# Expert stage of a routed graph network: tile loop unrolled, experts taken from packed words, GELU's bias read by a register

### What does this kernel compute?

```python
def ffn(x, enc_w, enc_b, sw_w, sw_b, w1, b1, w2, b2):    # E = 8, H = 384, R = 64
    xt = x.reshape(-1, d)
    x_enc = xt @ enc_w + enc_b
    route_prob = softmax(x_enc @ sw_w + sw_b, axis=-1)
    route_prob_max = max(route_prob, axis=-1)
    onehot = one_hot(argmax(route_prob, axis=-1), E)
    h = einsum('td,edr->ter', xt, w1) + b1[None]
    h = gelu(h, approximate=False) * onehot[..., None]
    out = einsum('ter,erd->td', h, w2) + onehot @ b2
    return out * route_prob_max[:, None]

x = x + gnn(layernorm(x), adj, ...)
x = x + ffn(layernorm(x), ...)
```

### What does the change do?

The pass over the tiles is unrolled on all engines. The experts of eight tiles are packed into one number, three bits each: VectorE multiplies the row of experts by place values, sums each eight and converts to integers. TensorE and ScalarE each read nine such words into registers once, and get a tile's expert by a shift and a mask. ScalarE's copy of the bias column goes, with its waits; GELU reads the column of the table of all experts at a register's offset. SyncE reads a tile's first row before its waits instead of after them.

```diff
@@ tile table, VectorE @@
                         dve.tensor_copy(tile_row[:], rows_of).then_inc(tiles_ready, 1)
-                        dve.tensor_copy(tile_expert[:], experts_of).then_inc(tiles_ready, 1)
-                        dve.wait_ge(table, 15)
+                        dve.tensor_tensor(placed_experts[:], experts_of, place_values[:], ALU.mult).then_inc(table, 1)
+                        dve.wait_ge(table, 16)
+                        dve.tensor_reduce(experts_by_word[:], placed_experts[:].rearrange("a (b k) -> a b k", k=RING),
+                                          AX_X, ALU.add).then_inc(table, 1)
+                        dve.wait_ge(table, 17)
+                        dve.tensor_copy(expert_words[:], experts_by_word[:]).then_inc(tiles_ready, 1)
@@ all engines @@
             def tiles(eng, step):
 
-                for i in range(RING):
-                    step(i, i)
-                with eng.Fori(1, TILES // RING) as block_of:
-                    for k in range(RING):
-                        step(block_of * RING + k, k)
-                for i in range(TILES, TILES + DEPTH):
+                for i in range(TILES + DEPTH):
                     step(i, i % RING)
+
+            def read_words(eng):
+
+                return [eng.value_load(expert_words[0:1, b:b + 1], min_val=0, max_val=(1 << BITS * RING) - 1)
+                        for b in range(TILES // RING)]
+
+            def expert_in(words, j):
+
+                return (words[j // RING] >> (BITS * (j % RING))) & (E - 1)
@@ SyncE @@
                     def load(j, k):
+                        row = sp.value_load(tile_row[0:1, j:j + 1], min_val=0, max_val=TAIL)
                         if past(j, RING):
                             sp.wait_ge(y_ready, T * (j - RING) + T)
                             sp.nop(nofuse=True)
                             sp.wait_ge(ids_kept, j - RING + 1)
-                        row = sp.value_load(tile_row[0:1, j:j + 1] if isinstance(j, int) else
-                                            tile_row[0:1, bass.ds(j, 1)], min_val=0, max_val=TAIL)
@@ TensorE @@
                     def output(j, k):
-                        e = pe.value_load(tile_expert[0:1, j:j + 1] if isinstance(j, int) else
-                                          tile_expert[0:1, bass.ds(j, 1)], min_val=0, max_val=E - 1)
+                        e = expert_in(words, j)
@@
                     pe.wait_ge(tiles_ready, 2)
+                    words = read_words(pe)
@@ ScalarE @@
                     def pick_w1(j, k):
-                        e = act.value_load(tile_expert[0:1, j:j + 1] if isinstance(j, int) else
-                                           tile_expert[0:1, bass.ds(j, 1)], min_val=0, max_val=E - 1)
+                        e = expert_in(words, j)
                         if past(j, 2):
                             act.wait_ge(hidden_done, j - 1)
                         act.copy(w1_pick[k % 2][:], w1_all[:, e, :, :].unsqueeze(2).broadcast_to([P, C, 2, R])
                                  ).then_inc(w1_picked, 1)
-                        if past(j, 2):
-                            act.wait_ge(gelu_ready, j - 1)
-                        act.copy(b1_pick[k % 2][:], b1_col[:, bass.ds(e, 1)]).then_inc(b1_picked, 1)
@@
                         act.wait_ge(hidden_done, j + 1)
-                        act.wait_ge(b1_picked, j + 1)
                         if past(j, 2):
                             act.wait_ge(gelu_top_ready, j - 1)
                             act.wait_ge(gelu_bottom_ready, j - 1)
                         act.activation(gelu_out[k % 2][:], hidden_banks[k % 2][:, 0:TILE], ACT.Gelu,
-                                       bias=b1_pick[k % 2][:, 0:1]).then_inc(gelu_ready, 1)
+                                       bias=b1_col[:, bass.ds(expert_in(words, j), 1)]).then_inc(gelu_ready, 1)
```

More of the change, by code:

```diff
@@ L43, in build @@
     assert S == P and D == C * P and C == 3 and L == 2 and 2 * R == P and B % RING == 0 and CAP % P == 0
-    assert TILES % RING == 0 and TILES >= 2 * RING and E <= P
+    BITS = E.bit_length() - 1
+    assert TILES % RING == 0 and TILES >= 2 * RING and E <= P and E == 1 << BITS and BITS * RING <= 24
     ctx = ExitStack()
@@ L66, in build @@
         tile_row = sb("tile_row", [1, TILES], I32)
-        tile_expert = sb("tile_expert", [1, TILES], I32)
+        expert_words = sb("expert_words", [1, TILES // RING], I32)
         again = sb("again", [P, TILES, T], I32)
@@ L159, in build @@
             w2_spare_bottom = ring_sb(2, "w2_spare_bottom", [P, D], F32R)
+            place_values = sb("place_values", [1, TILES], F32, gnn_ctx)
+            placed_experts = sb("placed_experts", [1, TILES], F32, gnn_ctx)
+            experts_by_word = sb("experts_by_word", [1, TILES // RING], F32, gnn_ctx)
             per_tile = {}
@@ L1063, in constants @@
                         dve.memset(logit_rows[:], 0.0).then_inc(pads_cleared, 1)
+                        for k in range(RING):
+                            dve.memset(place_values[:].rearrange("a (b k) -> a b k", k=RING)[:, :, k], float(1 << BITS * k))
                         dve.memset(ones[:], 1.0).then_inc(filled, 1)
@@ L1360, in build @@
             w1_pick = ring_sb(2, "w1_pick", [P, C, 2, R])
-            b1_pick = ring_sb(2, "b1_pick", [P, 1])
             gelu_out = ring_sb(2, "gelu_out", [P, TILE])
@@ L1373, in build @@
                 "n2_act_ready", "n2_dve_ready", "turned", "first_copied", "last_copied"))
-            w1_picked, b1_picked, hidden_done, gelu_ready, gelu_top_ready, gelu_bottom_ready = map(sem, (
-                "w1_picked", "b1_picked", "hidden_done", "gelu_ready", "gelu_top_ready", "gelu_bottom_ready"))
+            w1_picked, hidden_done, gelu_ready, gelu_top_ready, gelu_bottom_ready = map(sem, (
+                "w1_picked", "hidden_done", "gelu_ready", "gelu_top_ready", "gelu_bottom_ready"))
             y_done, y_ready = sem("y_done"), sem("y_ready")
@@ L1416, in _ @@
                     sp.wait_ge(pads_stored, 16 * (E + 1))
[L1417 to L1422, removed]
+                    sp.wait_ge(tiles_ready, 1)
+                    for j in range(TILES):
+                        load(j, j % RING)
                     for k in range(OUT_RING):
@@ L1525, in _ @@
                     act.wait_ge(tiles_ready, 2)
+                    words = read_words(act)
                     tiles(act, step)
```

### What does the profiler show before the change?

The page is one execution under the profiler, slowest core; times in us unless marked ns, Lnnn a source line. Parts: engine busy times, 40 slices in busy tenths (PEclk is TensorE's granted clock), DMA queues, the critical chain, the costliest instruction groups (busy, mean ns, idle before and its releaser), DMA issues. The chain is left out here.

```text
span 2165.9 us, 50215 instructions
## 1 busy us (share of the span) xinstructions
PE 2058.5 (95%) x12045; PEld 1895.7 (88%) x12046; DVE 1744.8 (81%) x5454; ACT 1513.5 (70%) x3901; POOL 1409.0 (65%) x3348
## 2 busy tenths in 40 slices
PE   6999999999999999999999999999999999578886
PEld 4998999999999999999999999999999999466665
DVE  5788888888888888888888888888888887567775
ACT  4777777777777777777777777777777777366563
POOL 2556666666666666676666666666666666546666
PEclk9999999999999999999999999999999999799998
DMA  7011111311111111111111111111111111167774
GB/s 193 27 31 50 45 45 47 116 47 48 43 46 50 47 50 42 50 50 50 50 42 50 50 50 50 43 47 47 50 47 45 44 49 34 56 200 210 230 225 131
DMA packets 94338, 153.20 MB, mean 71 GB/s; under 512 B 17621, under 2 KB 70875, under 8 KB 94082
## 3 DMA queue, kind: packets, MB, share of 16 engines
q1 hardware_dynamic: 75972, 99.61, 16.2%
q0 software_dynamic: 17408, 50.62, 6.2%
q10 hardware_dynamic: 704, 0.10, 0.0%
HBM read 96.11 MB, written 57.32 MB: 71 GB/s over the span
## 5 line engine op out<-in xcount | busy, mean ns | idle before, releaser
L419 PE MATMUL bank<-wT_hi,own_hi 128*128 128x384 f32 x1536 | 514.4, 335 | 1.6 <-ACT bank L628 1.6
L421 PE MATMUL bank<-wT_hi,own_lo 128*128 128x384 f32 x1536 | 514.9, 335 | 0.0
L420 PE MATMUL bank<-wT_lo,own_hi 128*128 128x384 f32 x1536 | 514.0, 335 | 0.0
L433 PE MATMUL bank<-own_hi 128*128 128x512 f32 x768 | 323.6, 421 | 5.5 <-ACT bank L642 5.4
L649 ACT ACTIVATE bank<-bank,sum_own 128x384 f32<-128x384 f32 x256 | 141.4, 552 | 232.2 <-issue 193.7
L435 PE MATMUL bank<-own_hi,own_lo 128*128 128x512 f32 x768 | 301.2, 392 | 0.0
L434 PE MATMUL bank<-own_lo,own_hi 128*128 128x512 f32 x768 | 300.2, 391 | 0.0
L419 PEld LDWEIGHTS bank<-wT_hi,own_hi 128*128 128x128 f32 x1536 | 289.1, 188 | 2.0 <-ACT bank L628 1.9
L420 PEld LDWEIGHTS bank<-wT_lo,own_hi 128*128 128x128 f32 x1536 | 288.9, 188 | 0.0
L421 PEld LDWEIGHTS bank<-wT_hi,own_lo 128*128 128x128 f32 x1536 | 288.8, 188 | 0.0
L1181 POOL TENSOR_TENSOR own_lo<-hT,own_hi 128x384 fp32r<-128x384 f32 x256 | 260.7, 1019 | 18.9 <-ACT own_hi L695 18.5
(11 more groups left out here) (210 smaller groups left out, 5791.7 us busy)
## 6 DMA issues: line engine op xcount, KB each, us to landing
tok<-buckets SPq DMA_DIRECT2D x72, 388.0 KB
x_in<-in_x_dram SPq DMA_DIRECT2D x128, 192.0 KB, 2.6
x_res<-in_x_dram SPq DMA_DIRECT2D x128, 192.0 KB, 2.4
adj_in<-in_adj_dram SPq DMA_DIRECT2D x128, 64.0 KB, 2.6
buckets<-pads SPq DMA_DIRECT2D x9, 388.0 KB
out_dram<-out_rows,row_ids POOLq DMA_INDIRECT x144
buckets<-rows,dest_words POOLq DMA_INDIRECT x128, 2.8
w_top<-in_L_ffn_w_dram SPq DMA_DIRECT2D x2, 768.0 KB
```

What stands on the lines that cost most here:

```text
L419: pe.matmul(o, hi, w_hi(l, m, c), start=False, stop=False, skip_group_check=True)
L420: pe.matmul(o, hi, w_lo(l, m, c), start=False, stop=False, skip_group_check=True)
L421: last = pe.matmul(o, lo, w_hi(l, m, c), start=False, stop=(c == C - 1), skip_group_check=True)
L433: pe.matmul(own_bank[:], hi, own_w_hi, start=False, stop=False, skip_group_check=True)
```

### How long did it take before?

| | |
|---|---|
| median of 3 runs | 2169.47 us (2167.57 to 2170.74) |
| the profiled execution, its own time | 2167.74 us |
| its span in the trace | 2165.9 us |
| mean granted TensorE clock, share of full speed | 0.989 |
| busy over the span: TensorE, VectorE, ScalarE, GpSimd | 95%, 81%, 70%, 65% |
| busy in 2000 to 2040 us (expert stage): the same | 32.54, 28.40, 23.73, 24.94 us of 40 |

### What was predicted before the run?

The prediction took VectorE as the floor, 2.85 us a tile, and expected the pace to fall from 3.52 about halfway, to 3.2: 0.32 us times 72 tiles, 23 us less, gives 2146 us, 2120 to 2173 in 8 cases of 10.

### Did it help?

Change in run time: +0.41%.

| | before | after |
|---|---|---|
| median | 2168.56 us of 13 runs (2164.08 to 2173.21) | 2178.38 us of 12 runs (2172.83 to 2183.4) |
| after over before | | 1.0041, 95% interval 1.0030 to 1.0052 |
| the profiled execution | 2167.74 us, span 2165.9 | 2174.59 us, span 2172.9 |

The change made the kernel slower by 0.4%, some 9 us. The forecast was 23 us faster.

A forecast was written before the change was run, and what follows sets the result against it.

The forecast's parts named there:

- a good part of the idle time is sequencer work: Expert stage: much of the waiting (50.6 us before GELU, 40.5 us "issue") was value loads and register arithmetic, removed by the change.
- the first stall: Before the loop, in unrolled steps: 4.27 us between GELUs once loads run again, so part hangs on transfers or instruction fetching.
- half of the gain: Expert stage: the pace falls only about halfway to the floor, to 3.2 us a tile, 23 us in all.
- The floor: Expert stage after the change: VectorE's two residuals of 0.608 us and four shorter operations allow 2.85 us a tile.
- the bias copy of 0.19 us: ScalarE, expert stage: removing this copy, 0.19 us a tile, alone is worth little since ScalarE idles anyway.
- instruction fetches are the strongest way to the slower side: Expert stage: tile transfers hold up fetches of 77 straight steps, each losing 0.15 us: 2180 us; slower overall had chance 0.15.

### Why was the prediction wrong?

**The main cause.** The change took away register work that didn't set the pace. It cut the register instructions of ScalarE from 0.65 to 0.16 us a tile and those of TensorE from 0.75 to 0.15, and the expert stage kept its pace, 3.44 us a tile before and 3.48 after. The pace was set by late completions of TensorE, that is, by semaphores that rise long after the time at which the profile has the work end: in the kernel before, 85% of the first product's rose over 0.3 us late, up to 3.8 us. They come with GpSimd's indirect stores. With the rows stored by SyncE in plain transfers instead (the scatter left out), no completion was late, the pace fell to 2.80 us and the kernel took 0.977 of the time of the kernel before; with all loads but the first eight left out and the indirect stores kept, it took 1.000. What it is about these stores, GpSimd as the issuer, the indirect addresses or the scattered order, stays open: the three went together.

**That a good part of the idle time is sequencer work.** This step failed. I read 50.6 us of waiting before GELU, with TensorE or an unknown releaser named, and 40.5 us of "issue" before the second product as value loads and register arithmetic. The trace shows the value loads at 0.28 us on ScalarE and 0.30 on TensorE at the median, and nearly all of them, 23.0 of 23.2 us and 23.8 of 23.8 us in the whole stage, ran while their engine was busy. By the semaphores' times the 50.6 us before GELU ended with a late completion of TensorE, the part with an unknown releaser too. The 40.5 us of "issue" before the second product were no issue either: they stand on the row of the weight load, and 32.5 us of its 44.4 us of idle time ended as VectorE's residual freed the bank. The matmul's own row in the view of waits showed it, 24.8 us for VectorE's residual and 4.9 us of "issue". Unrolling the steps alone, which takes away the loop's arithmetic, gave 0.9987 (0.9972 to 1.0003) of the time of the kernel before.

**That the first stall already shows in unrolled steps, so that part of the idle time isn't the loop.** Right, and it should have decided the case. The stall of 4.27 us between two GELUs stands in steps that were unrolled already, and the completion behind it was due 2.6 us after the first indirect store was issued. I took half of the gain off for it; all of it should have gone. I named transfers or fetches, and the transfers it was, but not the loads: the first eight had run without a late completion, and with all others left out the completions were late still.

**The floor.** That VectorE allows no less than 2.85 us a tile was mis-sized. It adds up the lengths of six instructions that overlap in part: VectorE's busy time in the kernel before, 28.40 us of 40 at 3.49 us a tile, is 2.5 us a tile. With the plain stores the stage ran at 2.80 us, under the supposed floor, with VectorE busy for 130.09 us of 150 and TensorE's matmuls for 145.70. That 2.80 is so near 2.85 is luck, and reaching it took another change than this one.

**That taking away the bias copy of 0.19 us is worth little.** Taking it away this way most likely cost time. GELU now needs a register operation between its wait and its start: 0.123 us from TensorE's completion to GELU instead of 0.024, in 42 of 72 tiles, and the table load of 1.28 us came behind the first wait instead of under it. With the copy put back the changed kernel took 1.0018 (1.0000 to 1.0035) instead of 1.0041 (1.0030 to 1.0052) of the kernel before. In a second pair, both with TensorE's shift and mask moved ahead of its waits, it took 1.0014 (0.9999 to 1.0028) instead of 1.0044 (1.0028 to 1.0060). Each pair's intervals just meet, but both point the same way, so about 0.25%, more than half of the loss, goes with the bias read by a register. The two measured delays account for up to 42 times 0.1 plus 0.9 us, that is 5.1 us or 0.23%, if every one of them counts, which wasn't shown tile by tile.

**That instruction fetches are the strongest way to the slower side.** The time I gave it, 2180 us, is close to the measured 2178.38 by luck: the mechanism isn't what happened. Fetches rose from 4 packets to 22 between 1930 and 2120 us, and the kernel with its steps unrolled and nothing else, with 25, lost nothing (0.9987).

**The rest.** Between the kernel with unrolled steps alone, at 0.9987 of the kernel before, and the changed kernel with the bias copied, at 1.0018, lie 0.31% that come with the packed words, though their intervals (to 1.0003 and from 1.0000) touch, so that part of it can be noise. TensorE's shift and mask of the packed word stand behind its waits, 0.15 us at the median; with them moved ahead the kernel took 1.0014, no difference, so they are not it. The two further VectorE operations, the nine value loads and SyncE's earlier read of the row were not tried apart. What these 0.3% are stays open.

### What carries over to other kernels?

A gap that ends with "TensorE", "unknown" or "issue" isn't the sequencer's by default: read the row of the matmul beside that of its weight load, compare the time at which TensorE's work ends by the profile with the time at which its consumers start, and look at what else began when that difference first appeared. Removing register work that runs while the engine is busy gained nothing here (0.5 to 0.6 us a tile on two engines). One register operation added between a wait and its instruction can cost: on ScalarE 0.10 us in 42 of 72 tiles went with some 0.25% of the time, while on TensorE 0.15 us behind the waits cost nothing that could be measured. When a stall already shows in steps that have the form the change would bring, the change won't remove it.

### What did the runs show of the hardware that I had not expected?

- With two indirect stores of GpSimd for each tile of 3.4 us, TensorE's completions come late; with plain stores of SyncE they don't. They rise in bursts: four semaphores of four pieces of work at 1926.67, 1926.73, 1926.83 and 1926.91 us in the kernel before, where the profile has them due between 1923.8 and 1926.1. The delay doesn't need loads (35 to 42% of completions over 0.3 us late with eight loads only) and isn't a matter of bytes a us (0% late at 280 GB/s). In the graph stage one indirect store goes out for each of 128 blocks, mostly some 7 us apart, and completions there are 0.014 us behind the modelled end at the median; so an indirect store by itself isn't enough.
- Loads cut from 388 to 4 KB made the kernel slower, 1.0072 (1.0054 to 1.0090), for a reason that wasn't found.
- A register operation between a wait and its instruction costs ScalarE 0.10 us of latency (0.024 to 0.123 us), while the operation itself takes 0.043 us.
